# Two chunks of x loaded during the first stage, the first centring placed before the bias sums, and PSUM rows filled in another order

## The chip, the cores and the metric

The kernel runs on one core of one Trainium2 chip. The metric is the device time of one launch in microseconds (us), from the first to the last instruction and what little lies around it. Smaller is better.

## The reference, cut to what matters

Two layers are applied to an image batch `x` of 32 x 56 x 56 pixels and 48 channels, in float32. The first is a convolution whose weights depend on the image. The second is a window-attention block (7 x 7 windows, 6 heads, shifted by 3) followed by a convolutional feed-forward part.

```python
x = _L0_conv_ref(x, ...)              # mask, softmax, per-image 3x3 conv, projection back, + x
h = _layer_norm(x, ln1_g, ln1_b)      # (x - mean) * rsqrt(var + eps) over 48 channels
h = jnp.roll(h, (-SHIFT, -SHIFT), axis=(1, 2))
qkv = window_partition(h) @ w_qkv + b_qkv
...                                   # softmax(q k + rel_bias + mask) v, projected, rolled back
x = x + o
y = _layer_norm(x, ln2_g, ln2_b)      # then 3x3 conv, gelu, 1x1 conv, + x
```

What matters here is the first layer norm. It needs, for each pixel, x minus its mean over the channels ("centring"), the variance of that, and the product with the inverse root. Gain and shift of the norm are folded into the weights and biases of the projections that follow: `w_q * g1`, and `b_q + w_q^T be1`, which the kernel calls the bias sums.

## The kernel before, in words

The program is three blocks, one after the other, with a barrier of all engines between two blocks: `layer0` (L94), `attention` (L450) and `feed_forward` (L1248). The first block writes its result to scratch in HBM, `x1s`, as 128 chunks (8 bands of 7 image rows by 16 pairs of images); chunk `n` is band `n // 16`, pair `n % 16`. The class `Ahead` (L1670) holds tiles and semaphores that live longer than one block, so that one block can load for the next; before the change it holds attention's packed weights `cw2`, and what the last block starts with.

**The first block** treats four groups of eight images (four pairs each). On SP's queue (L177 to L213) the order is: its weights, `load(0, 0)`, attention's weights, `load(1, 1)`, and then for each group `store(k, g)`, a wait until those stores have landed, and `load(k, g + 2)` (L206 to L211). A store of a pair waits for the last additions of that pair, which VectorE (DVE) and GpSimd (POOL) make. POOL begins with two memsets (L218, L219) and then adds the upper halves (L225). Pairs 0 and 1 of band 0, which are chunks 0 and 1, are written by group 0.

**The attention block** gives each engine its own list. Chunks run through a software pipeline: `each_chunk` (L529) calls `body(n)` for n from -3 to 130, where `body(n)` of an engine does its part of several chunks at once; the middle of the range is two hardware loops, the first and last few calls are written out. What the change touches:

- SP: waits for `xin_zeroed`, loads chunk 0 (L625), waits for `zeroed`; `body(n)` (L588) loads chunk n + 4, from n = -2 on after the centring of chunk n + 2 (`center_mm`).
- POOL: memsets of `xin` (L636), of `on` and `xres` (L639, L640), a copy into `vs` (L645), then its bodies.
- PE (TensorE): waits for the weights and `psum_rows_set`; three small products for the bias sums (L709), one more (L712) after DVE has used them; waits for `pad_set`, `folded`, `biases`, `vones_set`, `zeroed`; then its bodies. In `body(-3)` the only work is `centers`: the centring of chunk 0 into `ps_m` (L869, recorded at L721). In `body(-2)` it is the variance of chunk 0 (L799, recorded at L721) and the centring of chunk 1. In `body(-1)` it is the queries, keys and values of chunk 0, the variance of chunk 1 and the centring of chunk 2. `body(0)` begins with the scores of chunk 0 (L742).
- ACT (ScalarE): a table load (L915), waits for weights, `zeroed`, `xin_zeroed` and `psum_rows_set`; its `body(-3)` is `wrap` of chunk 0 (L920, needs the load, and the centring needs it), `squares` (L926) and `centered` (L932) of chunk 0.
- DVE: six memsets of spare PSUM rows, in the order `ps_s`, `ps_m`, `ps_s`, `ps_m`, `ps_k`, `ps_o` (L1067 to L1070, the last gives `psum_rows_set`); folded weights (L1073 to L1075), bias tables (L1078), bias sums (L1082 to L1086), padding of `y` (L1087, L1090), and at last `pad_set` (L1095), for which PE waits.

```python
            pe.wait_ge(psum_rows_set, 1)      # L706
            mm.then_inc(bias_mm, 1)           # L710
            pe.wait_ge(biases, 3)             # L711
            pe.wait_ge(pad_set, 1)            # L713
            body.engine = pe                  # L910
            each_chunk(body)                  # L911
```

Of the kernel before, what the change touches and what calls it, by code (L numbers as in the profile page):

```python
# [37 lines left out]
BO = 64  # L38
PP = BO + C
# [54 lines left out]
def layer0(nc, x, pack, x1s, ahead):  # L94
# [6 lines left out]
    with ctx:  # L101
# [74 lines left out]
        @block.sync  # L176
        def _(sp):  # L177
            sp.dma_start(cw[:, :], pack).then_inc(weights_in, 16)

            def load(k, g):  # L180
                for part, signal in ((slice(0, FIRST * T1), x_in[k]), (slice(FIRST * T1, HW), x_rest_in[k])):
                    for p in range(PAIRS):
                        row = (g * PAIRS + p) * P1
                        sp.dma_start(xt[k][:, p, part], x[row:row + P1, part]).then_inc(signal, 16)

            def store(k, g):


                wrap = SHIFT * W
                for r, (start, end) in enumerate(((0, 3), (3, RC - 1))):  # L190
                    for p in range(PAIRS):
                        pair = g * PAIRS + p
                        sp.wait_ge(low_done, turn(g, r, p) + 1)
                        sp.wait_ge(high_done, turn(g, r, p) + 1)
                        sp.dma_start(x1s[start:end, pair, :, :].rearrange("n c t -> c n t"),
                                     xt[k][:, p, wrap + start * T2:wrap + end * T2].rearrange(
                                         "c (n t) -> c n t", n=end - start)).then_inc(x_out[k], 16)
                        if r == 0:
                            sp.dma_start(x1s[RC - 1, pair, :, T2 - wrap:T2], xt[k][:, p, 0:wrap]).then_inc(x_out[k], 16)
                        else:  # L200
                            sp.dma_start(x1s[RC - 1, pair, :, 0:T2 - wrap], xt[k][:, p, wrap + end * T2:HW]).then_inc(x_out[k], 16)

            load(0, 0)
            sp.dma_start(ahead.cw2[:, :], ahead.pack2).then_inc(ahead.at_weights_in, 16)
            load(1, 1)
            for g in range(GROUPS):  # L206
                k = g % 2
                store(k, g)
                if g + 2 < GROUPS:
                    sp.wait_ge(x_out[k], (g // 2 + 1) * PAIRS * PIECES * 16)  # L210
                    load(k, g + 2)  # L211
            for k in range(2):
                sp.wait_ge(x_out[k], GROUPS // 2 * PAIRS * PIECES * 16)  # L213

        @block.gpsimd
        def _(pool):

            pool.memset(zero[:, :], 0.0)  # L218
            pool.memset(down[:, :, :], 0.0).then_inc(pad_zero, 1)  # L219

            def add_upper(g, r, p):

                pool.wait_ge(back_done, turn(g, r, p) + 1)
                out = upper(g, r, p)
                pool.tensor_tensor(out, out, back[turn(g, r, p) % 2][:, :, :], ALU.add).then_inc(high_done, 1)  # L225

            for g in range(GROUPS):
                for r in range(ROUNDS):
                    for p in range(PAIRS):
                        add_upper(g, r, p)  # L230
# [219 lines left out]
def attention(nc, x1s, x2s, ys, ahead):  # L450
# [7 lines left out]
    with ctx:  # L458
        def sb(name, shape, dtype=F32):
            return ctx.enter_context(nc.sbuf_tensor(name, shape, dtype))  # L460

        def sem(name):
            return ctx.enter_context(nc.semaphore(name))
# [2 lines left out]
        wqs, wks, wvs = sb("wqs", [PP, WD]), sb("wks", [PP, WD]), sb("wvs", [PP, WD])  # L466
        bqs, bks, bvs, bps = sb("bqs", [PP, 1]), sb("bks", [PP, 1]), sb("bvs", [PP, 1]), sb("bps", [PP, 1])
        bias = sb("bias", [QP, 2, 2, HN])
        xin = [sb(f"xin{a}", [PP, WS, XP]) for a in range(2)]
        xres = [sb(f"xres{a}", [PP, WS, W]) for a in range(2)]  # L470
        xc, sq, lnv, rstd = sb("xc", [PP, T2]), sb("sq", [PP, T2]), sb("lnv", [PP, T2]), sb("rstd", [PP, T2])
        h = sb("h", [PP, NWC, N])
# [19 lines left out]
        ps_m = ctx.enter_context(nc.psum_tensor("ps_m", [128, 2, 512], F32))  # L492
        ps_k = ctx.enter_context(nc.psum_tensor("ps_k", [128, 512], F32))

        xin_zeroed, zeroed, vones_set = sem("xin_zeroed"), sem("at_zeroed"), sem("vones_set")
        psum_rows_set = sem("psum_rows_set")
        xc_set, xc2_set = sem("xc_set"), sem("xc2_set")
        pad_ready, y_padded = sem("pad_ready"), sem("y_padded")
        folded, bias_mm, biases, bp_mm, tables, pad_set = (
            sem("folded"), sem("bias_mm"), sem("biases"), sem("bp_mm"), sem("tables"), sem("pad_set"))  # L500
        x_in = [sem(f"at_x_in{a}") for a in range(2)]
        x2_out = [sem(f"x2_out{a}") for a in range(2)]
        y_out = [sem(f"y_out{a}") for a in range(2)]
        xres_in = [sem(f"xres_in{a}") for a in range(2)]
# [15 lines left out]
        def w(name):  # L520
            return PACK2.at(cw, name)
# [22 lines left out]
        def has(n, ahead):  # L544

            return not isinstance(n, int) or 0 <= n + ahead < CHUNKS
# [17 lines left out]
        def _(sp):  # L564
            def load(n, a):
                for i in range(2):
                    sp.dma_start(xin[a][BO * i:BO * i + C, :, 0:W],
                                 x1s[n, C * i:C * i + C, :].rearrange("c (r n) -> c r n", r=WS)).then_inc(x_in[a], 16)
# [17 lines left out]
                                 y[a][BO * i:BO * i + C, :, :]).then_inc(y_out[a], 16)  # L586

            def body(n, m, a, low):  # L588
                if has(n, 4):
                    if has(n, 2):  # L590
                        sp.wait_ge(center_mm, n + 3)
                    load(n + 4, a)
                if has(n, -2):
                    store_x2(n - 2, a)
                if has(n, 0):
                    load_residual(n, a)
                if has(n, -3):
                    store_y(n - 3, 1 - a)
                if isinstance(n, int):
                    begin_last_stage(n)  # L600
# [20 lines left out]
                if n == first + 3:  # L621
                    load_xr(sp, ahead.x2s, 0, ahead.xr, ahead.x2_in)

            sp.wait_ge(xin_zeroed, 1)
            load(0, 0)  # L625
            sp.wait_ge(zeroed, 1)
            body.engine = sp
            each_chunk(body)
# [3 lines left out]

        @block.gpsimd
        def _(pool):
            for a in range(2):
                ins = pool.memset(xin[a][:, :, :], 0.0)  # L636
            ins.then_inc(xin_zeroed, 1)
            for a in range(2):
                pool.memset(on[a][:, :, :, :], 0.0)  # L639
                ins = pool.memset(xres[a][:, :, :], 0.0)  # L640
# [61 lines left out]

        @block.tensor
        def _(pe):
            pe.wait_ge(weights_in, 16)
            pe.wait_ge(psum_rows_set, 1)  # L706

            for i, name in enumerate(("wq", "wk", "wvd")):
                mm = pe.matmul(ps_k[0:PP, i:i + 1], w(name)[:, 0:PP], w("be1"), start=True, stop=True)  # L709
            mm.then_inc(bias_mm, 1)  # L710
            pe.wait_ge(biases, 3)  # L711
            pe.matmul(ps_k[0:PP, 3:4], w("wp")[:, 0:PP], bvs[:, :], start=True, stop=True).then_inc(bp_mm, 1)  # L712
            pe.wait_ge(pad_set, 1)  # L713
            pe.wait_ge(folded, 3)

            def straight(bank, weights, moving, i):


# [138 lines left out]
            def centers(n, a):  # L857
# [16 lines left out]
                if has(n, -2):  # L874
                    m2.then_inc(center2_mm, 1)

            def body(n, m, a, low):
                before, now, after = has(n, -1), has(n, 0), has(n, 1)
                if now:
                    scores(n, 0, a)  # L880
                if before:
                    values(n - 1, 0, 1 - a)
                if now:
                    scores(n, 1, a)
                queries_and_variance(n)
                if before:
                    transposes(n - 1, 3)
                if now:
                    scores(n, 2, a)
                keys_and_variance2(n)  # L890
                if before:
                    values(n - 1, 1, 1 - a)
                values_and_projection(n)
                if now:
                    scores(n, 3, a)
                    transposes(n, 0)
                if after:
                    value_rows(n + 1)
                if now:
                    transposes(n, 1)  # L900
                if before:
                    outputs(n - 1, 1 - a)
                centers(n, a)
                if now:
                    transposes(n, 2)

            pe.wait_ge(biases, 4)
            pe.wait_ge(vones_set, 1)
            pe.wait_ge(zeroed, 1)
            body.engine = pe  # L910
            each_chunk(body)  # L911

# [1 line left out]
        def _(act):  # L914
# [140 lines left out]
                    centered(n + 3)  # L1055

            act.wait_ge(weights_in, 16)
            act.wait_ge(zeroed, 1)
            act.wait_ge(xin_zeroed, 1)
            act.wait_ge(psum_rows_set, 1)  # L1060
            body.engine = act
            each_chunk(body)

        @block.vector
        def _(dve):
            for i in range(2):
                dve.memset(ps_s[BO // 2:BO, i, :], 0.0)  # L1067
                dve.memset(ps_m[BO // 2:BO, i, :], 0.0)
            dve.memset(ps_k[BO // 2:BO, :], 0.0)
            dve.memset(ps_o[BO // 2:BO, :], 1.0).then_inc(psum_rows_set, 1)  # L1070
            dve.wait_ge(weights_in, 16)

# [597 lines left out]
class Ahead:  # L1670


    def __init__(self, nc, ctx, pack2, pack3, x2s, ys):
        self.nc, self.ctx = nc, ctx
        self.pack2, self.pack3, self.x2s, self.ys = pack2, pack3, x2s, ys
        self.cw2 = self.sb("cw2", [128, PACK2.width])
        self.at_weights_in = self.sem("at_weights_in")

    def sb(self, name, shape):
        return self.ctx.enter_context(self.nc.sbuf_tensor(name, shape, F32))  # L1680

    def sem(self, name):
        return self.ctx.enter_context(self.nc.semaphore(name))
# [140 lines left out]
```

## Time and profile before

| | us |
|---|---|
| median of three runs | 2706.07 |
| the three runs | 2704.67, 2706.07, 2708.59 |
| the profiled execution, its own time | 2701.13 |
| its span, first to last instruction | 2699.3 |
| mean granted TensorE clock | 0.979 of 2.4 GHz |

The three blocks take about 305, 1600 and 790 us. The busy shares of the whole span are PE 95%, DVE 85%, ACT 74% and POOL 67%; they are averages over three blocks and say little of the seam between the first two, around 305 us, to which the change belongs.

### The profile page before, as it was taken

What the parts mean: (1) busy time and instruction counts of PE and PEld (TensorE: products, weight loads), DVE (VectorE), ACT (ScalarE), POOL (GpSimd) and SP (SyncE); (2) the same over time, 40 slices, a digit from 0 to 9 for tenths busy, and PEclk for the clock granted to TensorE, in tenths of its full rate; (3) what the DMA queues carried; (4) which work ended last, traced back from release to release, by engine and by line L of the source; (5) the groups of instructions that cost most, each with busy time, mean ns of one, the idle gap of its engine ahead of it and who ended that gap; (6) DMA issues with size and microseconds to landing.
All of it is one profiled execution on the core that took longest, in us unless ns stands there. A gap on an engine that the chain in (4) does not pass through costs nothing. (4 is left out here: it accounts for less than half of the span.)

```text
span 2699.3 us, 97690 instructions
## 1 busy us (share of the span) xinstructions
PE 2570.5 (95%) x35944; PEld 1613.8 (60%) x35944; DVE 2282.2 (85%) x3763; ACT 2005.2 (74%) x3750; POOL 1801.7 (67%) x2023
## 2 busy tenths in 40 slices
PE   6888699999999999999999999999699999999999
PEld 2333266666666666666666666666466666666666
DVE  1222389999999999999999999999599999999998
ACT  2444278888888888888888888888466666666665
POOL 0222377777777777777777777777466677777765
PEclk9989699999999999999999999999799999999999
DMA  6552312121222212121222222125779798888981
GB/s 163 145 144 73 93 34 54 46 54 48 52 50 50 52 47 53 46 54 47 52 50 50 52 47 53 47 54 101 125 135 158 130 154 150 143 152 135 155 142 37
DMA packets 235856, 231.15 MB, mean 86 GB/s; under 512 B 117872, under 2 KB 230608, under 8 KB 232720
## 3 DMA queue, kind: packets, MB, share of 16 engines
q1 hardware_dynamic: 235696, 228.97, 41.8%
q8 instruction: 106, 1.74, 0.3%
q14 instruction: 54, 0.44, 0.1%
HBM read 151.10 MB, written 77.76 MB: 85 GB/s over the span
## 5 line engine op out<-in xcount | busy, mean ns | idle before, releaser
L657 POOL TENSOR_TENSOR kex<-ks,cw 112x294 f32<-112x294 f32 x1024 | 779.1, 788 | 18.2 <-ACT ks L956 18.2
L651 POOL TENSOR_TENSOR s<-s,mx 113x588 f32<-113x588 f32 x256 | 300.7, 1174 | 354.5 <-DVE mx L1109 354.5
L1384 POOL TENSOR_TENSOR v<-ya 128x448 f32<-128x448 f32 x448 | 410.2, 948 | 124.4 <-PE ps_b L1455 124.4
L1102 DVE TENSOR_TENSOR s<-ps_s,bias 113x588 f32<-113x588 f32 x512 | 391.9, 765 | 81.0 <-PE ps_s L742 80.9
L754 PEld LDWEIGHTS ps_t<-cw,s 113*98 113x98 f32 x3072 | 288.5, 128 | 267.9 <-issue 227.5
L754 PE MATMUL ps_t<-cw,s 113*98 113x113 f32 x3072 | 398.4, 266 | 25.9 <-ACT pt L987 25.1
L1109 DVE TENSOR_REDUCE mx<-s 113x12 f32<-113x588 f32 x512 | 389.2, 760 | 8.9
L771 PEld LDWEIGHTS ps_o<-vs,pt 98*49 98x49 f32 x12288 | 302.4, 126 | 138.6 <-DVE on L1133 74.9
L742 PE MATMUL ps_s<-kex,q 48*49 48x294 f32 x4096 | 367.7, 424 | 1.5 <-issue 1.4
L980 ACT ACTIVATE s<-s 113x588 f32<-113x588 f32 x512 | 355.2, 694 | 1.9 <-POOL s L651 1.7
L987 ACT ACTIVATE pt<-ps_t 98x588 f32<-98x588 f32 x512 | 336.9, 658 | 18.9 <-PE ps_t L754 7.2
L1527 ACT ACTIVATE v_hi<-v 128x448 fp32r<-128x448 f32 x448 | 255.6, 572 | 120.6 <-POOL v L1384 112.3
L771 PE MATMUL ps_o<-vs,pt 98*49 98x18 f32 x12288 | 327.6, 199 | 0.0
L1630 DVE TENSOR_TENSOR v_lo<-v,v_hi 128x448 fp32r<-128x448 f32 x336 | 285.4, 875 | 0.0
L1115 DVE TENSOR_TENSOR s<-s,mx 113x588 f32<-113x588 f32 x256 | 240.5, 939 | 0.0
L225 POOL TENSOR_TENSOR xt<-xt,back 96x784 f32<-96x784 f32 x32 | 58.9, 1840 | 237.5 <-ACT back L355 237.5
L721 PE MATMUL ps_m<-sq,cw 48*64 48x392 f32 (+1 forms) x1024 | 213.9, 495 | 3.6 <-ACT sq L1001 2.5
L1392 POOL TENSOR_TENSOR v_lo<-v,v_hi 128x448 fp32r<-128x448 f32 x112 | 128.0, 1143 | 108.2 <-ACT v_hi L1527 108.2
L1546 ACT ACTIVATE hid_a<-pre_a,shift_a,cw 128x896 f32<-128x896 f32 x112 | 127.1, 1135 | 80.6 <-DVE pre_a L1624 80.6
L1404 PE MATMUL ps_a<-v_hi,wa_hi 128*128 128x448 f32 x448 | 176.5, 394 | 10.1 <-DVE v_lo L1630 9.8
L963 ACT ACTIVATE vc<-ps_m 112x784 f32<-112x784 f32 x128 | 105.6, 825 | 88.2 <-PE ps_m L721 88.2
L742 PEld LDWEIGHTS ps_s<-kex,q 48*49 48x49 f32 x4096 | 110.0, 120 | 93.0 <-issue 89.1
(171 smaller groups left out, 5995.3 us busy)
## 6 DMA issues: line engine op xcount, KB each, us to landing
ya<-y_chunks SPq DMA_DIRECT2D x64, 532.9 KB, 7.4
y_chunks<-y SPq DMA_DIRECT2D x256, 76.1 KB, 1.8
xin<-x_chunks SPq DMA_DIRECT2D x256, 73.5 KB, 2.5
xres<-x_chunks SPq DMA_DIRECT2D x256, 73.5 KB, 1.9
x_chunks<-xo SPq DMA_DIRECT2D x256, 73.5 KB, 1.8
out<-xr SPq DMA_DIRECT2D x30, 588.0 KB, 7.7
yb<-y_chunks SPq DMA_DIRECT2D x96, 177.6 KB, 12.4
xr<-x_chunks SPq DMA_DIRECT2D x32, 514.5 KB, 7.0
```

What stands on the lines that cost most here:

```text
L651: pool.tensor_tensor(by_head(s_sb[d]), by_head(s_sb[d]), mx[d][:, :, :].rearrange("q i h -> q (i h)").unsqueeze(2).to_broadcast([QP, 2 * H ...
L657: ins = pool.tensor_tensor(kex[a][:, win, :, :], ks[:, win, :].unsqueeze(1).to_broadcast([PP, HEADS, N]), w("head").unsqueeze(2).to_broadc ...
L742: mm = pe.matmul(ps_s[BO * u:BO * u + N, img, 0:HN], q[a][group, win, :], kex[a][group, win, :, :].rearrange("c h k -> c (h k)"), start=Tr ...
L754: mm = pe.transpose(ps_t[0:2 * N, i, j * 2 * BO:j * 2 * BO + QP], s_sb[d][:, i, part], w("ident"))
L771: mm = pe.matmul(ps_o[BO * u:BO * u + N, part:part + VW], pt[d][:, img, j, u, :], vs[a][:, block, :], start=True, stop=True)
L980: act.activation(s_sb[d][:, :, :], s_sb[d][:, :, :], ACT.Exp).then_inc(exp_done, 1)
L987: act.activation(pt[d][:, :, :, :, :].rearrange("q i j u n -> q i (j u) n"), ps_t[0:2 * N, :, 0:HEADS * BO].rearrange("q i (g n) -> q i g ...
L1102: dve.tensor_tensor(s_sb[d][:, :, :], ps_s[0:QP, :, 0:HN], bias[:, low, int(d == DUOS - 1), :].unsqueeze(1).to_broadcast([QP, 2, HN]), ALU ...
L1109: dve.tensor_reduce(mx[d][:, :, :].rearrange("q i h -> q (i h)"), by_head(s_sb[d]), AX.X, ALU.max).then_inc(max_done, 1)
L1384: pool.tensor_tensor(v[t % 2][:, term, :, :].rearrange("q a (r x) -> q a r x", r=R1), first, second, op).then_inc(v_set, 1)
L1527: act.activation(v_hi[t % 2][:, term, :, :], v[t % 2][:, term, :, :], ACT.Copy).then_inc(v_hi_set, 1)
L1630: dve.tensor_tensor(v_lo[t % 2][:, term, :, :], v[t % 2][:, term, :, :], v_hi[t % 2][:, term, :, :], ALU.subtract).then_inc(v_lo_dve, 1)
```

## The change

In the first block SP, after it has issued `load(0, 2)`, waits for `xin_zeroed` and loads chunks 0 and 1 into `xin`, which now belongs to `Ahead`. POOL zeroes `xin` in the first block. In the attention block the loads of chunks 0 and 1 and the memsets of `xin` are gone. PE does the centring of chunk 0 first, as soon as the weights and the rows of `ps_m` are there; everything that stood ahead of its bodies moves into `fold_biases`, called at the start of `body(-2)`. ACT no longer waits for `zeroed` and `psum_rows_set`. DVE fills `ps_m` first, then `ps_k`, `ps_s` and `ps_o`.

```diff
@@ layer0, sync
                     load(k, g + 2)
+                if g == 0:
+                    sp.wait_ge(ahead.xin_zeroed, 1)
+                    for a in range(2):
+                        for i in range(2):
+                            sp.dma_start(ahead.xin[a][BO * i:BO * i + C, :, 0:W],
+                                         x1s[0, a, C * i:C * i + C, :].rearrange("c (r n) -> c r n", r=WS)).then_inc(
+                                             ahead.at_x_in[a], 16)
@@ layer0, gpsimd
             pool.memset(down[:, :, :], 0.0).then_inc(pad_zero, 1)
+            for a in range(2):
+                ins = pool.memset(ahead.xin[a][:, :, :], 0.0)
+            ins.then_inc(ahead.xin_zeroed, 1)
@@ attention, sync
-                if has(n, 4):
-                    if has(n, 2):
-                        sp.wait_ge(center_mm, n + 3)
+                if has(n, 4) and has(n, 2):
+                    sp.wait_ge(center_mm, n + 3)
                     load(n + 4, a)
...
-            sp.wait_ge(xin_zeroed, 1)
-            load(0, 0)
             sp.wait_ge(zeroed, 1)
@@ attention, gpsimd
-            for a in range(2):
-                ins = pool.memset(xin[a][:, :, :], 0.0)
-            ins.then_inc(xin_zeroed, 1)
@@ attention, tensor
-            pe.wait_ge(weights_in, 16)
-            pe.wait_ge(psum_rows_set, 1)
...
+            def fold_biases():
+
+                pe.wait_ge(psum_rows_set, 1)
+
+                for i, name in enumerate(("wq", "wk", "wvd")):
+                    mm = pe.matmul(ps_k[0:PP, i:i + 1], w(name)[:, 0:PP], w("be1"), start=True, stop=True)
+                mm.then_inc(bias_mm, 1)
+                pe.wait_ge(biases, 3)
+                pe.matmul(ps_k[0:PP, 3:4], w("wp")[:, 0:PP], bvs[:, :], start=True, stop=True).then_inc(bp_mm, 1)
+                pe.wait_ge(pad_set, 1)
+                pe.wait_ge(folded, 3)
+                pe.wait_ge(biases, 4)
+                pe.wait_ge(vones_set, 1)
+                pe.wait_ge(zeroed, 1)
+
             def body(n, m, a, low):
                 before, now, after = has(n, -1), has(n, 0), has(n, 1)
+                if isinstance(n, int) and n == 1 - LEAD:
+                    fold_biases()
...
-            pe.wait_ge(biases, 4)
-            pe.wait_ge(vones_set, 1)
-            pe.wait_ge(zeroed, 1)
+            pe.wait_ge(weights_in, 16)
+            pe.wait_ge(psum_m_set, 1)
@@ attention, scalar
             act.wait_ge(weights_in, 16)
-            act.wait_ge(zeroed, 1)
-            act.wait_ge(xin_zeroed, 1)
-            act.wait_ge(psum_rows_set, 1)
+            act.wait_ge(ahead.xin_zeroed, 1)
@@ attention, vector
             for i in range(2):
+                ins = dve.memset(ps_m[BO // 2:BO, i, :], 0.0)
+            ins.then_inc(psum_m_set, 1)
+            dve.memset(ps_k[BO // 2:BO, :], 0.0)
+            for i in range(2):
                 dve.memset(ps_s[BO // 2:BO, i, :], 0.0)
-                dve.memset(ps_m[BO // 2:BO, i, :], 0.0)
-            dve.memset(ps_k[BO // 2:BO, :], 0.0)
             dve.memset(ps_o[BO // 2:BO, :], 1.0).then_inc(psum_rows_set, 1)
```

## Rows read from the trace of the kernel before

**Rows 1.** The page: the span, and the granted TensorE clock in 40 slices, in tenths.

```profile
span 2699.3 us, 97690 instructions
...
PEclk9989699999999999999999999999799999999999
```

**Rows 2.** Busy time by stretch around the seam: length, PE, PEld, DVE, ACT, POOL, clock, DMA.

```profile
291.00:305.00 14.00, 4.16 (x24) 0.87 (x16) 3.09 (x3) 2.73 (x3) 6.88 (x4) 0.51 0.80 233
305.00:313.00 8.00, 1.79 (x8) 1.64 (x8) 6.58 (x20) 1.51 (x2) 2.99 (x8) 0.50 0.22 38
313.00:331.00 18.00, 11.35 (x40) 3.51 (x44) 1.96 (x3) 6.01 (x13) 5.16 (x8) 0.50 0.10 18
331.00:346.00 15.00, 13.34 (x72) 6.45 (x66) 6.89 (x11) 6.30 (x12) 5.25 (x7) 0.51 0.20 51
346.00:360.00 14.00, 13.72 (x202) 8.47 (x202) 12.22 (x23) 9.84 (x19) 8.14 (x11) 1.00 0.11 24
```

**Rows 3.** Timeline, 305 to 313 us: start, duration, engine, line, operation, [idle before <-releaser].

```profile
305.07 1.28 ACT L915 ACT_TABLE_LOAD   x1 [6.57 <-PEq L101]
305.07 0.82 POOL L636 MEMSET xin<- 112x413 f32 x2 [4.66 <-POOLq L101]
305.24 0.48 DVE L1067 MEMSET ps_s<- 32x512 f32 x1 [6.62 <-PEq L101]
305.78 0.48 DVE L1068 MEMSET ps_m<- 32x512 f32 x1
...
305.92 2.96 SPq L567 DMA_DIRECT2D xin<-x_chunks  x4
...
308.58 1.25 PE L709 MATMUL ps_k<-cw 112*112 112x1 f32 x6 [11.04 <-DVE ps_o L1070]
...
308.81 1.57 DVE L1078 TENSOR_TENSOR bias<-cw 113x294 f32<-113x294 f32 x4
309.43 0.23 ACT L920 ACTIVATE xin<-xin 112x21 f32<-112x21 f32 x1 [3.08 <-DMA xin<-x_chunks]
310.31 0.20 DVE L1082 TENSOR_SCALAR bqs<-ps_k,cw 112x1 f32<-112x1 f32 x1
...
310.82 0.54 PE L712 MATMUL ps_k<-bvs,cw 112*112 112x1 f32 x2 [0.99 <-DVE bvs L1084]
```

**Rows 4.** Timeline, 311 to 360 us.

```profile
311.71 1.06 DVE L1090 COPY y<-pad 112x406 f32<-112x406 f32 x2
...
313.04 1.55 PE L721 MATMUL ps_m<-xin,cw 48*64 48x392 f32 x4 [1.69 <-DVEq L1095]
...
314.63 0.50 ACT L926 ACTIVATE sq<-ps_m 112x392 f32<-112x392 f32 x1 [4.97 <-PE ps_m L721]
...
315.66 1.54 PE L721 MATMUL ps_m<-sq,cw 48*64 48x392 f32 x4 [1.07 <-ACT xc L932]
...
325.36 5.16 POOL L657 TENSOR_TENSOR kex<-ks,cw 112x294 f32<-112x294 f32 x8 [17.30 <-ACT ks L956]
...
330.80 1.23 PE L742 MATMUL ps_s<-kex,q 48*49 48x294 f32 x4
...
347.69 0.71 PE L742 MATMUL ps_s<-kex,q 48*49 48x294 f32 x8
...
359.70 0.71 PE L742 MATMUL ps_s<-kex,q 48*49 48x294 f32 x8
```

**Rows 5.** Timeline of SP's queue in the first block, around the loads of group 2.

```profile
107.08 3.81 SPq L184 DMA_DIRECT2D xt<-x  x8
144.58 0.34 SPq L195 DMA_DIRECT2D x_chunks<-xt  x1
```

**Rows 6.** Timeline of POOL in the first block: its first addition.

```profile
76.25 1.84 POOL L225 TENSOR_TENSOR xt<-xt,back 96x784 f32<-96x784 f32 x1 [72.20 <-ACT back L355]
```

**Rows 7.** Busy time by stretch in the first block (columns as in Rows 2).

```profile
125.00:130.00 5.00, 3.68 (x57) 2.30 (x73) 1.13 (x4) 0.00 (x0) 0.00 (x0) 0.73 0.34 88
130.00:135.00 5.00, 5.00 (x200) 3.70 (x171) 0.00 (x0) 0.00 (x0) 0.00 (x0) 0.93 0.01 3
```

More of the change, by code:

```diff
@@ L468, in attention @@
         bias = sb("bias", [QP, 2, 2, HN])
-        xin = [sb(f"xin{a}", [PP, WS, XP]) for a in range(2)]
+        xin = ahead.xin
         xres = [sb(f"xres{a}", [PP, WS, W]) for a in range(2)]
@@ L493, in attention @@
         ps_k = ctx.enter_context(nc.psum_tensor("ps_k", [128, 512], F32))
-        xin_zeroed, zeroed, vones_set = sem("xin_zeroed"), sem("at_zeroed"), sem("vones_set")
-        psum_rows_set = sem("psum_rows_set")
+        zeroed, vones_set = sem("at_zeroed"), sem("vones_set")
+        psum_rows_set, psum_m_set = sem("psum_rows_set"), sem("psum_m_set")
         xc_set, xc2_set = sem("xc_set"), sem("xc2_set")
@@ L500, in attention @@
             sem("folded"), sem("bias_mm"), sem("biases"), sem("bp_mm"), sem("tables"), sem("pad_set"))
-        x_in = [sem(f"at_x_in{a}") for a in range(2)]
+        x_in = ahead.at_x_in
         x2_out = [sem(f"x2_out{a}") for a in range(2)]
@@ L704, in _ @@
         def _(pe):
-            pe.wait_ge(weights_in, 16)
-            pe.wait_ge(psum_rows_set, 1)
[L708 to L714, printed above, removed]
             def straight(bank, weights, moving, i):
@@ L1677, in __init__ @@
         self.at_weights_in = self.sem("at_weights_in")
+        self.xin = [self.sb(f"xin{a}", [PP, WS, XP]) for a in range(2)]
+        self.xin_zeroed = self.sem("xin_zeroed")
+        self.at_x_in = [self.sem(f"at_x_in{a}") for a in range(2)]
     def sb(self, name, shape):
```

## The prediction

> **What bounds the kernel here.** I read the page first: a span of 2699.3 us, and a granted clock at its upper level in nearly every slice, with one clear dip, the fifth slice, from 270 to 337 us [rows 1]. That dip is the seam between the first block and attention, and all that the change moves lies there or is moved out of there. Next I cut the seam into stretches [rows 2]. From 291 to 346 us the clock is at 0.50 or 0.51, its lower level (1.2 GHz), and after that at 1.00. From 305 to 313 PE is busy for only 1.79 us of 8 and DVE for 6.58: DVE's preparations set the pace. From 313 to 331 PE works 11.35 us of 18, and nobody else does much: this is a chain of single steps passed between PE and ACT. From 331 to 346 PE is busy 13.34 of 15, at the lower clock: there PE is the bound.
>
> Third, the timeline shows who releases whom. The barrier ends at 305.07; DVE then fills six stretches of PSUM rows, the first at 305.24 [rows 3]. Their last one releases PE's first small products at 308.58 [rows 3]. DVE is meanwhile at the bias tables until 310.38 (308.81 plus 1.57), uses the sums at 310.31, PE makes the last sum from 310.82 to 311.36, and DVE pads `y` until 312.77 (311.71 plus 1.06) [rows 3, 4]. Only then is PE let go: the centring of chunk 0 starts at 313.04, and the row names DVE's queue at L1095, the signal `pad_set`, as its releaser [rows 4]. The centring takes 1.55 us, ACT squares and copies it, and the variance follows at 315.66, released by ACT's copy [rows 4]. So two things stand in series that need not: DVE's preparations, and one centring with its squares.
>
> **Part by part.**
>
> *The centring moved ahead.* It needs the `ps_m` rows, the weights, and chunk 0 with its wrapped columns. With `ps_m` filled first, both its halves are done at 306.26 (two memsets, the second from 305.78 for 0.48) [rows 3]. ACT's table load ends at 306.35, and the wrap takes 0.23 [rows 3], so it is done at about 306.6; the load of x no longer stands in the way. The centring then runs from about 306.7 to 308.3 (1.55), at the lower clock as before, and ACT's squares and copy follow, which took from 314.63 to about 315.6 before [rows 4]; they end at about 309.3.
>
> *The bias sums behind it.* Their first products are released by DVE's last memset, at 308.58 as before: reordering six memsets of 0.48 us doesn't change when the sixth ends [rows 3]. PE is free by 308.3. So DVE's chain keeps its times, and `pad_set` still lets PE go at 313.04. Now the first thing behind it is not the centring but the variance of chunk 0, whose inputs have been there for 3.7 us. It starts at 313.04 in place of 315.66.
>
> *The sum.* 315.66 - 313.04 = **2.62 us** come off. That is less than the 6.3 us by which the centring itself moves (313.04 to 306.7): what is late next is `pad_set`, and behind it in PE's queue stands everything else.
>
> *Does it pass on?* After the variance each step waits for the one before it: POOL, for one, has been idle for 17.30 us when the keys reach it at 325.36 [rows 4], so nothing downstream is waiting for a fixed moment. Scores of chunk 0 then start at about 328.2, not 330.80 [rows 4]. Behind that comes the steady pipeline, whose loads are issued by `center_mm` and move along. I therefore carry 2.62 us to the end.
>
> *Loads in the first block.* Four issues take 2.96 us on SP [rows 3]. SP has issued group 2's loads by 110.89 (107.08 plus 3.81) and its next work is a store at 144.58 [rows 5]: 33 us of cover. The `xin_zeroed` wait there is long satisfied. The transfers queue behind group 2's and add to them: the DMA share falls to 0.34 by 130 and is 0.01 after it [rows 7], and group 2 is not wanted until group 1 is through, past 145. Cost zero; without the cover, 2.96 us.
>
> *POOL.* Two memsets of together 0.82 us [rows 3] go into an idle time of 72.20 us before POOL's first addition at 76.25 [rows 6]: zero. In attention POOL is 0.82 us earlier with `zeroed` and its copies, for which PE waits only along with `pad_set`: also zero. ACT's dropped waits gain only the wrap already counted. Later loads (chunk 2 onwards) are issued some us earlier: hidden either way.
>
> *What the trace does not show* is PE's first matmul at so early a moment of a block; its first one came 3.5 us after the barrier [rows 3]. From below the delay costs nothing. From above: were the centring to start only when the bias sums are released, these would come later by its whole 1.55 us, of which DVE would absorb 0.48 (it takes the sums at 310.31, and they are there at 309.83) [rows 3]. The gain would be 2.62 - 1.07 = 1.55 us. I take zero, since everything the centring needs has 1.9 us to spare, and keep the other end for the range.
>
> *The clock.* The slow stretch ends just before 346 [rows 2]. I take it that the rise moves along with PE's work, so that 2.62 stays 2.62. From the rows alone either is possible: in 313 to 346 PE was never without work for long, yet the clock stayed at its lower level for 33 us and rose only late in the densest part [rows 2]. The Trainium skill, "TensorE: Matmul & The Clock Gate", Part 1, says that the monitor that sets the clock does not restart with the kernel, so that the point of the rise differs between runs; that speaks against carrying a few us of slow work over in full. By that rule the rise would stay near 346 and the gain be 1.3 to 2.6 us; no run here shows which yet.
>
> **Against the runs shown.** The profiled execution took 2701.13 us, 1.83 us more than its span and 4.94 less than the median, 2706.07. The terms are differences inside it, so I take them off both: a profiled execution near 2698.5 and a median of 2706.07 - 2.62 = **2703.5 us**, 0.10% less. The three runs spread over 3.9 us, and about 0.2% (5.4 us) is what a measurement of this kernel tells from no change. The forecast is below that.
>
> **Rivals.**
>
> 1. *The rise of the clock stays where it is.* PE is then 2.62 us ahead at 346, but this work was done at the lower level; at 2.4 GHz it would have cost between half and all of that. Gain 1.3, time 2704.8. For it: the late rise. Against: a dense stretch is what preceded the rise here, and it moves with the work. Chance 0.17.
>
> 2. *The rise comes earlier in the work.* From 331 to 346 PE is busy 13.34 us at the lower level [rows 2]; at the upper level up to 6.7 us of this would go. If the rise falls in the middle of it, 3.3 + 2.62 = 5.9 us: 2700.2. For it: the stretch is nearly full of PE work from its start. Against: it was so before. Chance 0.13.
>
> 3. *Slower: the rise comes one chunk later.* From the scores of chunk 0 to those of chunk 1 it is 16.89 us (330.80 to 347.69), to the next 12.01 (347.69 to 359.70) [rows 4]. One more chunk at the lower level costs up to 4.88 us, against 2.62 gained: +2.3, or 2708.3. It decides from a bit over half a chunk of extra slow work on (2.62 / 4.88). Against: the second chunk's work is as dense as that in which the rise came. Chance 0.05.
>
> 4. *The change does less than it says:* the centring starts so late that it holds up the bias sums (1.55 us gained, 2704.5), or a later wait swallows what came off (2706.1). For it: PE's early start is unseen. Against: 1.9 us of slack and idle engines. Chance 0.13.
>
> **How the numbers follow.** The forecast has 0.52, the rivals 0.17, 0.13, 0.05, 0.13. Faster by over 0.2% is rival 2 and a small part of the forecast that the runs' own spread carries past 5.4 us: 0.15. Slower by over 0.2% needs rival 3 with twice its price, or a spread to match: 0.04. The rest, 0.81, lies within. The range goes from rival 2's 2700.0 to 2706.6, just over a gain of nothing; rival 3 and the ends of the spread lie outside, some 2 in 10.
>
> **What would show it.** Right: the centring of chunk 0 before 308.5 and released by ACT's wrap or DVE's memset; the products of L709 still released at 308.6; the variance of chunk 0 at 313.0 with DVE's queue as its releaser; first scores near 328.2; no gap in the first block at 110 us or before 145. Wrong: bias sums later than 309, first scores that do not move, or a slow stretch whose end moves by much more than 3 us either way.

## The result, and the profile after

| | before | changed |
|---|---|---|
| median of the runs, first comparison | 2708.86 us (22 runs) | 2702.68 us (22 runs) |
| ratio, first comparison | | 0.9979 [0.9973, 0.9985], that is 5.7 us off [4.1, 7.3] |
| span of the profiled execution | 2699.3 us | 2699.7 us |

The changed kernel is faster by 0.21%, at the edge of the 0.2% that the prediction counted as no change. One of the 22 runs of before took 3818.31 us and is left out of the ratio, which gives 5.7 us where the medians as they stand lie 6.2 apart. The two spans in the table differ by only 0.4 us, and the other way: one profiled execution of each is too little for a difference of this size, so the seam has to be read by itself. The timeline of the changed kernel from 306 to 317 us, start and duration first:

```profile
306.55 1.28 ACT L924 ACT_TABLE_LOAD   x1 [6.63 <-PEq L101]
...
306.73 1.03 DVE L1074 MEMSET ps_m<- 32x512 f32 x2 [6.68 <-PEq L101]
...
307.85 0.23 ACT L929 ACTIVATE xin<-xin 112x21 f32<-112x21 f32 x1
...
308.22 1.54 PE L714 MATMUL ps_m<-xin,cw 48*64 48x392 f32 x4 [9.26 <-ACT xin L929]
...
309.43 0.48 DVE L1079 MEMSET ps_o<- 32x512 f32 x1
...
309.97 1.28 PE L875 MATMUL ps_k<-cw 112*112 112x1 f32 x6 [0.21 <-DVE ps_o L1079]
...
310.20 0.49 ACT L941 ACTIVATE xc<-ps_m 112x392 f32<-112x392 f32 x1
...
313.18 1.06 DVE L1099 COPY y<-pad 112x406 f32<-112x406 f32 x2
...
314.41 1.54 PE L714 MATMUL ps_m<-sq,cw 48*64 48x392 f32 x4 [1.58 <-DVEq L1104]
```

The barrier ended at 306.55 here, against 305.07 in [rows 3], so everything is counted from it. The centring starts at 1.67 us (308.22), released by ACT's wrap; before it was at 7.97 (313.04). The bias sums follow at 3.42, still released by DVE's last memset; before at 3.51. ACT's copy of the centred chunk ends at 310.69. From then on the inputs of the variance are there, and PE, apart from the last bias sum, waits for `pad_set`: the variance starts at 7.86, and its row now carries DVE's queue as its releaser, the mark that the centring carried in [rows 4]. Before it was at 10.59. So 2.73 us come off there. The first scores of chunk 0 and of chunk 1 in the same timeline:

```profile
324.11 5.16 POOL L661 TENSOR_TENSOR kex<-ks,cw 112x294 f32<-112x294 f32 x8 [15.41 <-ACT ks L965]
...
329.54 1.23 PE L735 MATMUL ps_s<-kex,q 48*49 48x294 f32 x4
...
346.43 0.71 PE L735 MATMUL ps_s<-kex,q 48*49 48x294 f32 x8
```

From the barrier that is 22.99 and 39.88 us; in [rows 3, 4] it was 25.73 and 42.62. The 2.74 us are still whole 40 us after the barrier: the stretch between the two rows is 16.89 us in both kernels.

The first block's SP queue after the change:

```profile
108.52 3.60 SPq L184 DMA_DIRECT2D xt<-x  x8
112.16 11.34 SPq L216 DMA_DIRECT2D xin<-x_chunks  x4
146.03 0.35 SPq L195 DMA_DIRECT2D x_chunks<-xt  x1
```

The four new issues take 11.34 us in place of the 2.96 of [rows 3]. The shortest, median and longest of them, in ns, in the kernel after (first row) and of the same loads in the kernel before (second row):

```profile
L216 SPq DMA_DIRECT2D xin<-x_chunks x4: 604/843/8919, 112.2 to 114.6; - x4
L567 SPq DMA_DIRECT2D xin<-x_chunks x4: 560/606/713, 305.9 to 308.3; - x4
```

So nearly all of the difference is one issue, the last, which held SP for 8.92 us. It is the twelfth in a row on this queue, behind group 2's eight loads; that these are the reason is likely, but no run separates it. The issues are done at 123.5, and the next store is at 146.03: the cover of [rows 5] holds with 22 us to spare. POOL's first lines show the moved memsets in the idle time of [rows 6]:

```profile
3.99 0.82 POOL L228 MEMSET xin<- 112x413 f32 x2
77.70 1.85 POOL L235 TENSOR_TENSOR xt<-xt,back 96x784 f32<-96x784 f32 x1 [72.88 <-ACT back L365]
```

The rise of the clock, in two stretches of 2 us of the kernel after (length, PE, PEld, DVE, ACT, POOL, clock, DMA):

```profile
342.00:344.00 2.00, 2.00 (x13) 2.00 (x12) 0.14 (x1) 1.64 (x3) 0.56 (x1) 0.55 0.00 0
344.00:346.00 2.00, 1.54 (x12) 0.72 (x11) 2.00 (x4) 0.69 (x2) 0.00 (x0) 1.00 0.00 0
```

and the same of the kernel before:

```profile
344.00:346.00 2.00, 2.00 (x12) 1.83 (x10) 0.89 (x2) 1.28 (x3) 0.00 (x0) 0.55 0.00 0
346.00:348.00 2.00, 1.89 (x19) 0.94 (x18) 1.90 (x4) 0.86 (x2) 0.02 (x1) 1.00 0.00 0
```

It went up just before 344 (37 us after the barrier) and just before 346 (41 us after it). One pair of profiles would not show that it moves with the work, since the moment differs from one execution to another. All profiles do: the rise came 37.2 to 37.3 us after the barrier in the three of the changed kernel, and 38.4 to 40.7 us after it in the eight, given with the experiments below, of kernels whose variance starts at 10.6 us.

What is not explained by the seam is the rest: it gives 2.7 us, and the timed runs gave 5.7 [4.1, 7.3]. The experiments look for the other 3 us and for what sets the seam.

### The profile page after: what moved, and what is told of

Read it like the earlier page. It is cut to its first block and busy times, and to the rows that moved or that the text cites. A ratio compares the mean times of both kernels' runs of the same rounds, so it can differ in the third digit from the quotient of the medians.

```text
span 2699.7 us, 97689 instructions
## 1 busy us (share of the span) xinstructions
PE 2573.7 (95%) x35944; PEld 1613.8 (60%) x35944; DVE 2278.3 (84%) x3763; ACT 2001.5 (74%) x3750; POOL 1800.9 (67%) x2023
## 6 DMA issues: line engine op xcount, KB each, us to landing
xin<-x_chunks SPq DMA_DIRECT2D x256, 73.5 KB, 2.5
xres<-x_chunks SPq DMA_DIRECT2D x256, 73.5 KB, 1.9
x_chunks<-xo SPq DMA_DIRECT2D x256, 73.5 KB, 1.8
```

## The experiments

The theory of the prediction is called the seam theory: all that counts is when PE may begin the variance of chunk 0, and DVE's `pad_set` sets that. Its rivals: the tiles' new places, the loads' new place, or the clock (before usually has its rise later than in the first profile, and the change takes more off in such executions). Kernels in which the variance of chunk 0 starts at 10.6 us are said to have the unshifted seam.

| kernel | barrier to variance of chunk 0, us | barrier to scores of chunk 1, us | ratio to before, 95% interval |
|---|---|---|---|
| before, three profiles | 10.58 to 10.59 | 42.06 to 42.62 | |
| before again | 10.58 | 42.06 | 0.9996 [0.9987, 1.0005] |
| tiles placed elsewhere | 10.59 | 42.62 | 1.0008 [0.9996, 1.0020] |
| loads ahead only | 10.59 | 42.62 | 1.0000 [0.9991, 1.0009] |
| changed, first | 7.86 | 39.88 | 0.9979 [0.9973, 0.9985] |
| changed, second | 7.86 | 39.92 | 0.9985 [0.9976, 0.9994] |
| changed, third | 7.87 | 39.90 | 0.9984 [0.9975, 0.9993] |
| changed, DVE's chain longer by five copies | 9.21 | 41.24 | 0.9987 [0.9978, 0.9996] |
| changed, by ten copies | 10.57 | 42.44 | 0.9996 [0.9987, 1.0005] |
| changed, padding of y later | 6.80 | 38.83 | 0.9977 [0.9968, 0.9986] |
| changed, fold_biases split | 4.63 | 36.68 | 0.9970 [0.9959, 0.9982] |

**Before again.** No edit.

> The kernel before, unchanged, to see how far one profile of it can be trusted. Every theory: no difference in time. Seam theory (what comes off is the variance's earlier start, 2.6 us): from the end of the barrier to the scores of chunk 1 again 42.6 us, as in the first profile. Clock theory (before usually has its clock rise later than in that first profile, which was the fastest execution of all): 44 to 47 us here.

0.9996, no difference. The seam took 42.06 us in this profile, since the clock rose a little earlier in the work (38.7 us after the barrier, against 40.7 in the first profile); the first profile and a later look gave 42.62 and 42.61. The clock theory's 44 to 47 us is not there.

**The tiles placed elsewhere.**

```diff
-        xin = [sb(f"xin{a}", [PP, WS, XP]) for a in range(2)]
+        xin = ahead.xin
@@ Ahead
+        self.xin = [self.sb(f"xin{a}", [PP, WS, XP]) for a in range(2)]
```

> Before, but the two xin tiles belong to the long-lived class, so that all other tiles of the first two blocks lie elsewhere; order and loads as before. Placement theory (the 3 us beyond the seam come from where the tiles lie): 3 us faster, ratio 0.9989. Seam, clock and load theories: no difference, within 1 us.

1.0008 [0.9996, 1.0020]: the interval does not hold the 0.9989 of the placement theory, which falls.

**Loads ahead only.** The changed kernel with `fold_biases()` called ahead of the bodies.

```diff
             pe.wait_ge(psum_m_set, 1)
+            fold_biases()
             body.engine = pe
@@
-                if isinstance(n, int) and n == 1 - LEAD:
-                    fold_biases()
```

> The changed kernel, but PE again makes the bias sums and waits for everything ahead of its first centring; loads in the first block, ACT's waits and the order of the memsets as changed. Seam theory: the centring is released by the same signal as before, so 0 to -0.3 us against before. Load theory (fewer transfers at the seam, or the loads' new place, give the rest): 3 us faster than before.

1.0000 [0.9991, 1.0009]. Its timeline shows why: the centring, its data long there, is held by the same signal as before and 7.97 us after the barrier (308.88):

```profile
308.88 1.28 ACT L923 ACT_TABLE_LOAD   x1 [6.65 <-PEq L101]
...
316.85 1.55 PE L714 MATMUL ps_m<-xin,cw 48*64 48x392 f32 x4 [1.69 <-DVEq L1103]
...
319.47 1.54 PE L714 MATMUL ps_m<-sq,cw 48*64 48x392 f32 x4 [1.07 <-ACT xc L940]
```

The load theory's 3 us (0.9989) lie outside the interval. The loads, the memsets of `xin`, ACT's shorter waits and the new order of the PSUM rows leave the seam where it was, and are by themselves worth nothing that the runs can tell (2.4 us either way). They are what the moved centring needs.

**The changed kernel again, on two further occasions.** No edit.

> The changed kernel, unchanged, on the chip of the next three, since the chips' medians of before differ by up to 3 us. Seam theory: ratio 0.9990 (2.7 us off). Theory of a second cause (3 us beyond the seam, as in the first comparison's 0.9979): 0.9979 again. In the profile 39.9 us from the end of the barrier to the scores of chunk 1.

> The changed kernel once more, to see whether more comes off than the seam shows. Seam theory: 2.7 us, ratio 0.9990, and in the profile 39.9 us from the barrier to the scores of chunk 1. Theory of a further gain that no stretch of the profiles shows: 4 to 6 us, ratio 0.9979 to 0.9985, as in the two comparisons so far.

0.9985 and 0.9984, that is 4.1 us [1.6, 6.5] and 4.3 us [1.9, 6.8], with the seam at 39.92 and 39.90 us. Both intervals hold the seam's 2.7, and both hold the first comparison's 5.7 as well. Weighted by their intervals, the three comparisons together come to about 5.0 us, 1.2 either way (an estimate from the three ratios). That is more than the seam gives.

**DVE's chain made longer, by five copies.**

```diff
             ins.then_inc(y_padded, 1)
+            for tile in (xc2, sq2, lnv2, rstd2, xo[0][:, :, :].rearrange("c r n -> c (r n)")):
+                dve.tensor_copy(tile[:, :], pad[:, 0:1].to_broadcast([PP, T2]))
             dve.wait_ge(biases, 4)
```

> The changed kernel with five more DVE copies of 112x392 ahead of the signal that lets PE go, 0.53 us each by the pace of the two that stand there, 2.65 us in all. Seam theory: the variance of chunk 0 is back at 10.5 us after the barrier, the scores of chunk 1 at 42.5, and the gain is gone: ratio 1.000 to before, +2.65 us to changed. Theory of a second cause elsewhere: 3 us of the gain remain, ratio 0.9989.

The edit was half as strong as meant: a copy of 112x392 took 0.27 us from start to start, not the 0.53 of the two that pad `y`:

```profile
313.74 0.35 DVE L1102 COPY xc<-pad 112x392 f32<-112x392 f32 x1
314.01 0.36 DVE L1102 COPY sq<-pad 112x392 f32<-112x392 f32 x1
```

The variance moved by 1.35 us, the scores by 1.36, and the ratio of 0.9987 [0.9978, 0.9996] tells neither theory from the other.

**By ten copies.** The same with ten tiles, which puts the variance where it was before the change.

> The changed kernel with ten DVE copies of 112x392 ahead of the signal that lets PE go, 0.27 us each as measured with five, 2.7 us in all: the variance of chunk 0 at 10.6 us after the barrier, the scores of chunk 1 at 42.6, as before. Seam theory (all of the gain is the seam's, and what the clock adds to it): no gain left, ratio 1.000, and executions with a granted clock of 0.975 or less come back (21 of 92 of the kernels with the unshifted seam had one, none of 62 with a shifted one). Theory of a second cause elsewhere: 1 to 2 us of gain remain, ratio 0.9995.

0.9996 [0.9987, 1.0005]: no gain that the runs can tell is left, with all else of the change in place. The variance and the scores of chunk 1:

```profile
311.83 1.28 ACT L924 ACT_TABLE_LOAD   x1 [6.50 <-PEq L101]
...
322.40 1.54 PE L714 MATMUL ps_m<-sq,cw 48*64 48x392 f32 x4 [4.29 <-DVEq L1108]
...
354.27 0.71 PE L735 MATMUL ps_s<-kex,q 48*49 48x294 f32 x8
```

PE now waits 4.29 us for DVE's queue, the changed kernel 1.58. The interval still allows up to 3.5 us left over, so it excludes a second cause of more than that, not a smaller one. The executions with little clock came back in 2 of 11, and this profile happens to be one (0.974): the extra time at the lower level is in the first block, whose mean clock is 0.90 where that of the changed kernel's first profile was 0.93. The barrier ended at 311.83, up to 8 us later than in other profiles. The first block as a whole:

```profile
0.00:305.00 305.00, 254.22 (x3208) 93.92 (x3208) 76.22 (x184) 112.86 (x164) 61.30 (x39) 0.90 0.48 128
```

In this execution the extra time at the lower level lies ahead of the seam, not behind the barrier as the clock theory had it; it is the only profiled execution of 0.975 or less, so for the others this is not shown. One count does stand out: of the executions of the experiments and of the changed kernel, 27 of 136 with the unshifted seam had 0.975 or less, and 1 of 73 with a shifted one (0.974, in the changed kernel's third set). The loads in the first block do not make them rarer, since with the loads alone it was 3 of 11. What does, no run shows.

**Three looks for an execution with little clock.** The kernel before, and the one with its tiles elsewhere, twice.

> The kernel before, one profile, to catch an execution with little granted clock. Clock theory: where the mean granted clock is 0.975 or less, the extra time at the lower level lies behind the barrier of the first block, and the scores of chunk 1 come later than 42.6 us after it. If it lies in the first block or at the second seam instead, the change has nothing to do with it.

> As the look at the kernel before, with the tiles placed elsewhere, where 5 of 12 executions had a clock of 0.975 or less. Same readings: extra time at the lower level behind the first barrier (clock theory), or elsewhere.

> A second look at the kernel with the tiles placed elsewhere, with the same readings: the extra time at the lower level lies behind the first barrier (clock theory), or elsewhere.

None of the three had one (0.978, 0.976, 0.978). The one at 0.976 has a mean clock of 0.91 in its first block, so there, too, more of the lower level lies ahead of the seam. They add three profiles of the unshifted seam: 42.61, 42.22 and 41.88 us from the barrier to the scores of chunk 1, and the variance at 10.58 and 10.59. The rise came 40.7, 39.1 and 38.4 us after the barrier, so where the clock rises in the work makes up to 0.74 us of difference, from one execution to another of the same order of work.

**The padding of y later.** If DVE's chain sets the variance, taking its last 1.06 us off that chain must show.

```diff
-            for a in range(2):
-                ins = dve.tensor_copy(y[a][:, :, :], pad[:, 0:1].unsqueeze(2).to_broadcast([PP, WS, YW]))
-            ins.then_inc(y_padded, 1)
             dve.wait_ge(biases, 4)
...
             dve.engine_nop().then_inc(pad_set, 1)
+            for a in range(2):
+                ins = dve.tensor_copy(y[a][:, :, :], pad[:, 0:1].unsqueeze(2).to_broadcast([PP, WS, YW]))
+            ins.then_inc(y_padded, 1)
```

> The changed kernel with the two copies that pad y moved behind the signal that lets PE go. Seam theory (DVE's chain now sets the start of the variance): 1.06 us further off, the variance at 6.8 us after the barrier, ratio to before 0.9986. Theory that something else holds PE (the squares, the loads, the first matmul of the block): nothing further.

The variance at 6.80 us (7.86 less 1.06), the scores 1.05 earlier, PE's wait for DVE's queue down from 1.58 to 0.52. The timed ratio, 0.9977 [0.9968, 0.9986], has the theory's 0.9986 at its edge:

```profile
312.72 1.28 ACT L924 ACT_TABLE_LOAD   x1 [6.58 <-PEq L101]
...
319.52 1.54 PE L714 MATMUL ps_m<-sq,cw 48*64 48x392 f32 x4 [0.52 <-DVEq L1101]
```

**fold_biases split.** The products stay at the start of `body(-2)`; the last sum goes behind the variance, and the five waits at the end of `fold_biases` go to the start of `body(-1)`, whose queries are the first to need the folded weights.

```diff
                     fold_biases()
+                if isinstance(n, int) and n == 2 - LEAD:
+                    await_tables()
@@
                 queries_and_variance(n)
+                if isinstance(n, int) and n == 1 - LEAD:
+                    last_bias()
```

> The changed kernel with fold_biases in three: its first products at the start of body(-2), the last sum behind the variance of chunk 0, the waits at the start of body(-1). The variance and the centring of chunk 1 need none of DVE's preparations. Seam theory: variance at 4.8 us after the barrier in place of 7.9, the queries of chunk 0 at 9.7 in place of 12.9, so 3.2 us further off, ratio to before 0.9978. If the bias sums, which now come later, set the pace instead: nothing further, or a loss of up to 1.5 us.

The variance at 4.63 us, the queries at 9.81 (318.17 less 308.36), the scores of chunk 1 at 36.68: 3.2 us earlier than in the changed kernel. The ratio, 0.9970 [0.9959, 0.9982], is the best of all, 8.1 us faster than before [4.9, 11.1]; it beats before clearly. The intervals of the two ratios overlap, but the runs were made on one occasion, and there the medians are 2698.26 us (7 runs) and 2701.85 us for the changed kernel (11 runs): 3.6 us, close to the seam's 3.2.

```profile
308.36 1.28 ACT L934 ACT_TABLE_LOAD   x1 [6.58 <-PEq L101]
...
311.78 1.28 PE L875 MATMUL ps_k<-cw 112*112 112x1 f32 x6 [0.21 <-DVE ps_o L1089]
312.99 1.56 PE L714 MATMUL ps_m<-sq,cw 48*64 48x392 f32 x4
...
315.45 1.54 PE L714 MATMUL ps_m<-xin,cw 48*64 48x392 f32 x4 [0.44 <-ACT lnv L956]
318.17 0.85 PE L721 MATMUL ps_m<-h,wqs 48*48 48x392 f32 x1 [1.18 <-ACT xc L951]
...
345.04 0.71 PE L735 MATMUL ps_s<-kex,q 48*49 48x294 f32 x8
```

No row of this stretch names DVE's queue (`DVEq`) any more. What the main chain still waits for here is ACT.

## Why the prediction was right, and where its size was off

**The place and the mechanism: right.** `pad_set` was named as what is late next, and it is: it releases the variance, and moving it by +2.7, +1.35 and -1.06 us moved the scores of chunk 1 by +2.6, +1.36 and -1.05. The prediction said that the centring would move by 6.3 us and only 2.62 come off; measured in the profile 6.30 and 2.73.

**The terms at zero: right.** The reordering, the loads and the waits together, without the moved centring, gave 1.0000 [0.9991, 1.0009]. The issues in the first block took nearly four times the 2.96 us that was their price without cover, but they had the cover. PE's early first matmul, the one unknown that was bounded (0 to 1.07 us lost), came at 1.67 us after the barrier where 1.63 was worked out: zero was the right end. The reason given for it, 1.9 us to spare, was too generous: what counts is that the centring be through when the bias sums are released, by the prediction's own times 308.3 against 308.58, and PE then waited only 0.21 us for DVE (the row at 309.97).

**The clock.** The prediction let the rise move along with the work; it did. Rival 1, that it stays and leaves a gain of 1.3 us, is refuted for the profiles: the three of the changed kernel have the scores of chunk 1 at 39.88 to 39.92 us, 2.0 to 2.7 us ahead of every one of the eight with the unshifted seam (41.88 to 42.62). The Trainium skill, "TensorE: Matmul & The Clock Gate", Part 1, has the point of the rise differ between runs, and the profiles of the unshifted seam agree (38.4 to 40.7 us after the barrier), but at the scores of chunk 1 that is worth 0.74 us, less than that rival's price. Nor do the profiles show rivals 2, 3 and 4: none of the changed kernel has the scores 5.9 us earlier or 2.3 later, and the variance starts 2.7 us earlier in each, not 1.55 or nothing. The timed 5.7 us of the first comparison is near rival 2's price all the same, and the timed executions have no rows.

**Two slips in reading.** The page's row of the clock [rows 1] has a second dip, 0.7 in slice 29, where the last block begins; nothing hung on it, since the last block takes the same time in the profiles of both orders (below). And rival 2's time is 2700.2 us, while the range begins at 2700.0.

**The sum: too small against the timed runs.** The step that failed is the one that equates the seam's 2.62 us with the change of the median. It gave 0.10% and the three comparisons 0.21, 0.15 and 0.16% (5.7, 4.1 and 4.3 us); the first one's interval lies above 2.62. That the predicted 2703.5 us stands so close to the 2702.68 measured is luck, two errors that cancel: before's median over 22 runs is 2708.86, not the 2706.07 of the three runs shown, and 2.62 us off that would have been 2706.2, 3.6 us too slow.

**What stays open.** Where the other 1.4 to 3 us come from. By the runs neither the tiles' place (1.0008 [0.9996, 1.0020]) nor the loads (1.0000 [0.9991, 1.0009]) gives 3 us, though the second interval would allow 2.4; and undoing the shift alone leaves at most 3.5 us (0.9987). The rarer executions with little clock are a small part of it: without those of 0.975 or less the means of before and of the changed kernel still differ by 3.9 and 4.6 us in the second and third set of runs.

Four kernels with a shifted seam were timed on one occasion, and there the medians 2702.18, 2701.85, 2699.81 and 2698.26 us follow the seams of 41.24, 39.92, 38.83 and 36.68 us: 3.9 us of time for 4.6 of seam. So the surplus lies between all of them and before, whose 29 runs they share.

In the profiles it does not show: the spans of before are 2699.3, 2701.5 and 2700.9 (mean 2700.57), those of the changed kernel 2699.7, 2697.3 and 2696.2 (mean 2697.73), a difference of 2.84 us. Over eight profiles with the unshifted seam and six with a shifted one, the barrier ends at 307.6 and 307.3 us on average, from the scores of chunk 1 to the last block's first matmul it is 1565.4 and 1565.0, and the last block takes 787.4 and 787.1. The first of these averages is the weak one: single profiles of either kind scatter by 3 us there (standard deviation), so 1.5 us between the averages could come by chance, and a surplus made in the first block could hide in it. The profiled executions of before lie 3 to 8 us below the medians of their comparisons, those of the changed kernel 1 to 6 us; whether the unprofiled ones lose more at the old seam was not seen, since only profiled executions have rows.

## What to carry to other kernels

Where an engine's queue begins with preparations that wait for a second engine, look for the first piece of the main chain that needs none of them, and put it ahead; what that gains is set by the next signal in the queue, not by how far the piece moves (here 2.7 of 6.3 us). Then ask of each wait behind it which instruction needs it first: moving five waits to the queries, and the last sum behind the variance, took another 3.2 us off the seam. Loading data earlier gave nothing that could be measured until the instruction that uses it was also let go earlier.

## What the runs showed that was not expected

- Four DMA issues of 73.5 KB that took 2.96 us on an idle queue took 11.34 us right behind eight loads on the same queue. Three of them were about as quick as before (0.60 to 0.98 us); the fourth held the issuing engine for 8.92 us.
- The end of the first block varied from 303.9 to 312.7 us between profiles whose first block had the same order of computation. The two that ended last, at 311.8 and 312.7, had a mean clock of 0.90 and 0.92 in it, the three that ended first 0.93. That scatter alone is more than the whole effect of the change.
- DVE's copy of 112x392 from one column took 0.27 us from start to start, while that of 112x406 into `y` from the same column, by another access pattern, took about 0.53 (1.06 for two).
